# Cross attentions: the score product of queries and keys in three rounded terms in place of native float32

### Which function is being tuned?

```python
# layer 0
xq = _ada_ln(x_q, t_vec, Wss_q, bss_q)
xkv = _ada_ln(x_kv, t_vec, Wss_kv, bss_kv)
q = (xq @ Wq + bq).reshape(B, Lq, nh, dh)
kv = (xkv @ Wkv + bkv).reshape(B, Lkv, 2, nh, dh)
scores = jnp.einsum('bqhd,bkhd->bhqk', q, k) / jnp.sqrt(jnp.float32(dh))
attn = jax.nn.softmax(scores, axis=-1)
out = jnp.einsum('bhqk,bkhd->bqhd', attn, v).reshape(B, Lq, H)
return x_q + (out @ Wp + bp)
# layer 1, after the self-attention
xc = _ln(x, normc_w) * (1 + sc_x) + sh_x
qc = (xc @ cq_W).reshape(b, s, H, HD)
kc = (cond_tokens @ ck_W).reshape(b, LC, H, HD)
vc = (cond_tokens @ cv_W).reshape(b, LC, H, HD)
cross = _attn(qc, kc, vc, cond_kv_mask[:, None, None, :]).reshape(b, s, d) @ co_W
x = x + g_x * cross
```

### Which lines change?

The score product becomes three rounded (fp32r) products: high query by high key, high query by low key, low query by high key. Queries: ScalarE writes the rounded high half straight from PSUM, and VectorE subtracts it from the same PSUM tile for the low half, four times per batch (query_low). Keys: GpSimd splits them once in the prologue; both halves are stored to HBM and loaded per batch. The shifted scores go straight into the probabilities' tile and are exponentiated in place, the attention's high and low halves have five slots in place of two times four, and the mask's row is kept once per batch and repeated for the four heads by its access pattern. The schedule gets the new step query_low after score.

```diff
-        keys = sb("keys", [P, 8, 4 * L])
+        keys = sb("keys", [P, 2, 4 * L])
+        keys_high, keys_low = sb("keys_high", [P, 8, 4 * L], F32R), sb("keys_low", [P, 8, 4 * L], F32R)
+        k.keys_low = nc.dram_tensor("ctx_keys_low", (2, B, NG, P, L), F32).ap()
...
-                sp.wait_ge(k_evac, i + 1)
-                sp.dma_start(k.keys[layer][4 * half:4 * half + 4, m].rearrange("b p t -> p b t"),
-                             keys[:, i % 8, :].rearrange("p (b t) -> p b t", b=4)).then_inc(k_out, 16)
+                sp.wait_ge(k_low, i + 1)
+                for to, part in ((k.keys, keys_high), (k.keys_low, keys_low)):
+                    sp.dma_start(to[layer][4 * half:4 * half + 4, m].rearrange("b p t -> p b t"),
+                                 part[:, i % 8, :].bitcast(F32).rearrange("p (b t) -> p b t", b=4)).then_inc(k_out, 16)
...
             sp.wait_ge(gates_out, 48)
-            sp.wait_ge(k_out, 16 * 16)
+            sp.wait_ge(k_out, 16 * 32)
             sp.wait_ge(v_out, 16 * 2 * len(vtiles))
                 pool.sem_inc(q.sem, q.credit)
+
+            def keys_split(i):
+                pool.wait_ge(k_evac, i + 1)
+                if i == 8:
+                    pool.wait_ge(k_out, 16 * 16)
+                pool.tensor_copy(keys_high[:, i % 8, :], keys[:, i % 2, :]).then_inc(k_high, 1)
+                pool.wait_ge(k_high, i + 1)
+                pool.tensor_tensor(keys_low[:, i % 8, :], keys[:, i % 2, :], keys_high[:, i % 8, :].bitcast(F32), ALU.subtract).then_inc(k_low, 1)
+
             pool.memset(k.ident[:, :], 0.0).then_inc(ident_z, 1)
...
+            for i in range(8):
+                keys_split(i)
+            for i in range(8, 16):
+                keys_split(i)
...
-                    act.wait_ge(k_out, 16 * 8)
+                if n >= 2:
+                    act.wait_ge(k_low, n - 1)
-                    act.activation(keys[:, n % 8, :], acc[n % 2][:, 0:4 * L], ACT.Identity, bias=bk[:, m:m + 1]).then_inc(k_evac, 1)
+                    act.activation(keys[:, n % 2, :], acc[n % 2][:, 0:4 * L], ACT.Identity, bias=bk[:, m:m + 1]).then_inc(k_evac, 1)
-                    act.copy(keys[:, n % 8, :], acc[n % 2][:, 0:4 * L]).then_inc(k_evac, 1)
+                    act.copy(keys[:, n % 2, :], acc[n % 2][:, 0:4 * L]).then_inc(k_evac, 1)
...
-        self.keys_in = count("keys_in", HG, 16)
+        self.keys_in = count("keys_in", 2 * HG, 16)
+        self.query_low = count("query_low", NG)
...
-        queries = [sb(f"queries{n}", [P, NG, S]) for n in range(2)]
-
-        keys = [sb(f"keys{n}", [P, NG, GL]) for n in range(2)]
+        qh, ql = [sb(f"qh{n}", [P, NG, S], F32R) for n in range(2)], [sb(f"ql{n}", [P, NG, S], F32R) for n in range(2)]
+        keys = [[sb(f"keys{n}{x}", [P, NG, GL], F32R) for x in ("h", "l")] for n in range(2)]
-        scores = sb("scores", [P, 4, GL])
-        ah, al = [sb(f"ah{n}", [P, NG, S], F32R) for n in range(2)], [sb(f"al{n}", [P, NG, S], F32R) for n in range(2)]
+        ah, al = sb("ah", [P, NG + 1, S], F32R), sb("al", [P, NG + 1, S], F32R)
-            mask_u8, mask_add, ones = sb("mask_u8", [1, B * L], U8), sb("mask_add", [P, B, HG, L], BF16), sb("ones", [P, P], BF16)
+            mask_u8, mask_add, ones = sb("mask_u8", [1, B * L], U8), sb("mask_add", [P, B, L], BF16), sb("ones", [P, P], BF16)
...
+        def att_slot(g, par):
+
+            return NG if g == 0 and par else g
+
-        def schedule(eng, weights, score, turn, query, query_out, attend, attend_out, norm_in, norm, project, project_out, next_weights):
+        def schedule(eng, weights, score, turn, query, query_out, query_low, attend, attend_out, norm_in, norm, project, project_out, next_weights):
...
                         query_out(b + 1, n // 2 - 1, 1 - par)
-                    if rest == 1 and g >= 0:
+                    if rest == 1 and g >= 0 and g != 1:
                         attend_out(b, g, par)
-                    elif rest == 1 and before:
+                    elif rest == 1 and g < 0 and before:
                         attend_out(b - 1, g + NG, 1 - par)
                     score(b, n, par)
+                    if after and n % 2 == 0 and 2 <= n <= 2 * NG:
+                        query_low(b + 1, n // 2 - 1, 1 - par)
                     if n >= TURN_LAG:
...
                         attend(b - 1, g + NG, 1 - par)
+                    if rest == 1 and g == 1:
+                        attend_out(b, g, par)
                     if after2:
...
                 query_out(0, m, 0)
+                query_low(0, m, 0)
             for n in range(STEPS):
...
-                    sp.dma_start(keys[par][rows, :, r * L:(r + 1) * L],
-                                 k.keys[layer][bass.ds(b, 1)].rearrange("o g p t -> (o p) g t")[rows]
-                                 ).then_inc(c.keys_in.sem, 16)
+                    for to, part in zip(keys[par], (k.keys, k.keys_low)):
+                        sp.dma_start(to[rows, :, r * L:(r + 1) * L].bitcast(F32),
+                                     part[layer][bass.ds(b, 1)].rearrange("o g p t -> (o p) g t")[rows]
+                                     ).then_inc(c.keys_in.sem, 16)
...
-                pool.memset(mask_add[:, :, :, :], 0.0).then_inc(mask_zeroed, 1)
-            for n in range(2):
-                pool.memset(keys[n][:, :, :], 0.0).then_inc(keys_zeroed, 1)
+                pool.memset(mask_add[:, :, :], 0.0).then_inc(mask_zeroed, 1)
+            for place in (*keys[0], *keys[1]):
+                pool.memset(place[:, :, :].bitcast(F32), 0.0).then_inc(keys_zeroed, 1)
...
                 if layer == 0:
-                    act.activation(queries[par][:, m, :], dense[m % 2][:, :], ACT.Identity, bias=bq[:, m:m + 1]).then_inc(c.dense_out.sem, 1)
+                    act.activation(qh[par][:, m, :], dense[m % 2][:, :], ACT.Identity, bias=bq[:, m:m + 1]).then_inc(c.dense_out.sem, 1)
                 else:
-                    act.copy(queries[par][:, m, :], dense[m % 2][:, :]).then_inc(c.dense_out.sem, 1)
+                    act.copy(qh[par][:, m, :], dense[m % 2][:, :]).then_inc(c.dense_out.sem, 1)
 
                 n0 = b + off
-                if n % HG == 0:
-                    act.wait_ge(c.turned.sem, c.turned.at(n0, n + HG - STEPS))
                 act.wait_ge(c.shifted.sem, c.shifted.at(n0, n + 1))
-                act.activation(probs[:, n, :], scores[:, n % 4, :], ACT.Exp, scale=SCALE).then_inc(c.exped.sem, 1)
+                act.activation(probs[:, n, :], probs[:, n, :], ACT.Exp, scale=SCALE).then_inc(c.exped.sem, 1)
 
...
                 act.wait_ge(c.attended.sem, c.attended.at(b + off, g + 1))
-                act.copy(ah[par][:, g, :], att_ps[:, :]).then_inc(c.att_high.sem, 1)
+                if g == 1:
+                    act.wait_ge(c.projected.sem, c.projected.at(b + off - 1, TT))
+                act.copy(ah[:, att_slot(g, par), :], att_ps[:, :]).then_inc(c.att_high.sem, 1)
 
 
 
                 for q in (c.row_max, c.shifted, c.summed,
-                          c.inverted, c.att_low, c.gated):
+                          c.inverted, c.att_low, c.gated, c.query_low):
                     dve.sem_inc(q.sem, q.credit)
                 dve.wait_ge(mask_zeroed, 1)
-                dve.tensor_scalar(mask_add[0:1, :, :, :], mask_u8[:, :].rearrange("p (b t) -> p b t", b=B).unsqueeze(2).broadcast_to([1, B, HG, L]),
+                dve.tensor_scalar(mask_add[0:1, :, :], mask_u8[:, :].rearrange("p (b t) -> p b t", b=B),
                                   BIG16, -BIG16, ALU.mult, ALU.add).then_inc(mask_done, 1)
...
                 n0 = b + off
-                raw, out = heads4(score_ps[n % 2][:, 0:GL]), heads4(scores[:, n % 4, :])
+                raw, out = heads4(score_ps[n % 2][:, 0:GL]), heads4(probs[:, n, :])
+                if n % HG == 0:
+                    dve.wait_ge(c.turned.sem, c.turned.at(n0, n + HG - STEPS))
                 dve.wait_ge(c.scored.sem, c.scored.at(n0, n + 1))
-                dve.wait_ge(c.exped.sem, c.exped.at(n0, n - 3))
                 dve.tensor_reduce(mx[:, n % 2, :], raw, AX_X, ALU.max).then_inc(c.row_max.sem, 1)
...
             def attend_out(b, g, par):
+                place = att_slot(g, par)
                 dve.wait_ge(c.att_high.sem, c.att_high.at(b + off, g + 1))
-                dve.tensor_tensor(al[par][:, g, :], att_ps[:, :], ah[par][:, g, :].bitcast(F32), ALU.subtract).then_inc(c.att_low.sem, 1)
+                dve.tensor_tensor(al[:, place, :], att_ps[:, :], ah[:, place, :].bitcast(F32), ALU.subtract).then_inc(c.att_low.sem, 1)
+
+            def query_low(b, m, par):
+                high = qh[par][:, m, :].bitcast(F32)
+                dve.wait_ge(c.dense_out.sem, c.dense_out.at(b + off, 5 + m))
+                if layer == 0:
+                    dve.scalar_tensor_tensor(ql[par][:, m, :], dense[m % 2][:, :], bq[:, m:m + 1], high, ALU.add, ALU.subtract).then_inc(c.query_low.sem, 1)
+                else:
```

(40 more changed lines are left out.)

### Where does the old version spend its time?

How to read it: one execution, slowest core, us unless ns; L and a number is a source line. 1 busy time by engine, 2 the same in 40 slices (tenths; PEclk the granted TensorE clock), 3 DMA queues, 4 the chain that set the end, 5 groups by cost and what they waited for, 6 DMA issues and landing times. The chain is left out here.

```text
span 2653.0 us, 45332 instructions
## 1 busy us (share of the span) xinstructions
PE 2468.6 (93%) x13712; PEld 1838.1 (69%) x13712; DVE 1588.8 (60%) x4096; ACT 1247.1 (47%) x2692; POOL 1003.9 (38%) x1234
## 2 busy tenths in 40 slices
PE   7789999868999999999998789999899999999997
PEld 4357677556776767667675467776678888888886
DVE  3168788656667666667676377778544434443442
ACT  1155555328787777878777355455331111111110
POOL 0024444346666566666665324444301101110111
PEclk9889999889999999999999899999999999999998
DMA  9511122233233332423333011313231101100110
GB/s 276 153 66 58 62 93 79 94 99 102 68 89 81 92 100 60 113 66 93 80 105 112 22 59 65 102 63 107 85 118 52 52 0 51 51 29 22 51 36 16
DMA packets 129476, 207.42 MB, mean 78 GB/s; under 512 B 39903, under 2 KB 40672, under 8 KB 129264
## 3 DMA queue, kind: packets, MB, share of 16 engines
q1 hardware_dynamic: 119023, 171.36, 22.0%
q0 software_dynamic: 10240, 33.56, 3.4%
HBM read 115.87 MB, written 38.65 MB: 58 GB/s over the span
## 5 line engine op out<-in xcount | busy, mean ns | idle before, releaser
L1467 DVE CUSTOM_DVE_ANT_0 s_scores<-s_ps_score,s_mask_add 128x512 f32<-128x512 f32 x512 | 333.4, 685 | 257.2 <-PE s_ps_score L1547 247.1
L1342 POOL TENSOR_SCALAR s_probs<-s_probs,s_inv 128x512 f32<-128x512 f32 x512 | 350.0, 697 | 266.5 <-DVE s_inv L1474 265.6
L1383 ACT ACTIVATE s_probs<-s_scores,s_low_score 128x512 f32<-128x512 f32 x512 | 366.8, 721 | 88.8 <-DVE s_low_score L1467 68.3
L1392 ACT COPY s_probs_t<-s_ps_turn 128x512 f32<-128x512 f32 x512 | 272.3, 583 | 129.6 <-PE s_ps_turn L1557 129.5
L1726 ACT ACTIVATE m_hid<-m_ps_hid,m_b 128x512 f32<-128x512 f32 x128 | 88.3, 690 | 508.8 <-PE m_ps_hid L104 472.4
L859 POOL TENSOR_TENSOR x_probs<-x_probs,x_inv 128x308 f32<-128x308 f32 x256 | 198.4, 778 | 330.8 <-DVE x_inv L972 329.1
L1557 PEld LDWEIGHTS s_ps_turn<-ident,s_probs 128*128 128x128 f32 x2048 | 232.8, 142 | 109.7 <-POOL s_probs L1342 51.4
L1557 PE MATMUL s_ps_turn<-ident,s_probs 128*128 128x128 f32 x2048 | 273.2, 277 | 29.2 <-ACT s_probs_t L1392 23.4
L1755 DVE CAST m_hh<-m_hid 128x512 fp32r<-128x512 f32 x128 | 57.0, 445 | 358.5 <-ACT m_hid L1726 358.5
L910 ACT ACTIVATE x_probs<-x_scores 128x308 f32<-128x308 f32 x256 | 118.0, 461 | 326.9 <-DVE x_scores L982 326.6
L104 PE MATMUL m_ps_hid<-k_xh,k_w 128*128 128x512 f32 x768 | 250.8, 392 | 2.7 <-ACT m_hid L1726 1.5
(11 more groups left out here) (163 smaller groups left out, 5125.1 us busy)
## 6 DMA issues: line engine op xcount, KB each, us to landing
s_stack<-s_high_part SPq DMA_DIRECT2D x512, 64.0 KB, 2.0
x_after_cross<-k_res POOLq DMA_DIRECT2D x64, 256.0 KB, 2.4
norm_x<-x_after_cross SPq DMA_DIRECT2D x16, 1024.0 KB, 7.9
s_stack<-s_with_cos SPq DMA_DIRECT2D x256, 64.0 KB, 2.0
k_res<-x_after_cross SPq DMA_DIRECT2D x16, 1024.0 KB, 6.1
p_w<-L_xcond_adaLN_W SPq DMA_DIRECT2D x9, 1024.0 KB, 14.2
norm_x<-x SPq DMA_DIRECT2D x8, 1024.0 KB, 5.3
k_res<-x SPq DMA_DIRECT2D x8, 1024.0 KB, 5.3
```

What stands on the lines that cost most here:

```text
L1342: pool.tensor_scalar(tile, tile, inv[:, n % PR:n % PR + 1], 0.0, ALU.mult, ALU.add).then_inc(probs_done.sem, 1)
L1383: act.activation(probs[:, n % PR, :], scores[:, n % 2, :], ACT.Exp, bias=low_score[:, n % PR:n % PR + 1], scale=-1.0, accum_out=sums[:, n ...
L1392: act.copy(probs_t[:, r, 2 * i:2 * i + 2, :], turn_ps[i][:, :].rearrange("p (c n) -> p c n", c=2)).then_inc(turned_out.sem, 1)
L1467: dve.tensor_tensor_reduce(scores[:, n % 2, :], score_ps[n % 2][:, :], mask_add[:, 2 * half + n % 2, :], 1.0, BIG, ALU.add, ALU.min, low_s ...
```

### How long did it take before?

| | |
|---|---|
| time before | 2654.33 us, median of 3 runs (2652.72 to 2658.65) |
| profiled execution | 2654.66 us, span 2653.0 us |
| mean granted TensorE clock | 0.973 |
| busy: TensorE / weight loads | 2468.6 us (93%) / 1838.1 us (69%) |
| busy: VectorE / ScalarE / GpSimd | 1588.8 us (60%) / 1247.1 us (47%) / 1003.9 us (38%) |
| TensorE, native score products of both layers | 512 passes (two per product), 183.9 us busy |
| VectorE idle just before the maximum of a score, in 200 to 500 us, for want of the score | 11.6 us |

### What did the forecast say?

TensorE was taken to bound the cross attentions; 23 us saved on scores, less 9 for VectorE subtractions and 2 for key splits and transfers, gave 12 us less: 2642 us, between 2622 and 2664.

### Did it help?

Change in run time: +1.1%.

The kernel after the change takes 2684.75 us, median of 4 runs (2682.02 to 2686.47), against 2653.52 us before: ratio 1.0113, 95% interval 1.0096 to 1.0131. It is 31 us slower; the forecast was 12 us faster.

The account below looks back on a forecast made before the run.

Parts of the forecast that it names:

- TensorE sets the pace in the steady stretches: In the two cross attentions TensorE was taken as the bound: busy 99% of a steady stretch, VectorE 83%.
- Three terms hold TensorE for 0.43 us where the native product held it for 0.52 us: Cross-attention scores: three rounded 308-column terms at an estimated 0.145 us each, saving 0.09 us a score.
- 23 us in all from this: Cross attentions: 0.09 us saved on each of 256 score products, 23 us in all.
- The 64 subtractions take 44 us of VectorE and cost a fifth, 9 us: VectorE's packed cross-attention steps: 64 query low halves at 0.69 us; most should hide, 9 us charged.
- the prologue's key splits and the doubled key transfers run beside other work; I give them 2 us: GpSimd's key splits in the prologue and the doubled key transfers: overlapped with other work, 2 us charged.
- The way named for the other side, VectorE's lag stopping TensorE for all 44 us: Cross attentions: VectorE's subtractions stop TensorE for all 44 us, ending at 2677 us; chance of slower 0.20.

### Why was the prediction wrong?

The main cause of the measured outcome, 31 us slower, lies outside the scores' steady stretches. The change doubled the key stores of the prologue, in rows of 308 bytes, which delayed the first query product of layer 0 (the first cross attention) from 136.8 to 156.7 us; and it put the low halves of the first batch's queries ahead of the second batch's norm on VectorE, which lengthened the start of the two cross attentions by 8.1 and 9.1 us. With the norm put first and the low halves' stores left out (the high halves loaded in their place, so a changed computation), the kernel took 2650.88 us in place of 2684.75; with the norm first and all halves stored in rows of 1232 bytes, 2650.28 us, beside 2651.88 us for the kernel before on that chip. So even with both causes mended the change gained nothing that can be told from noise.

- **TensorE sets the pace in the steady stretches: right in layer 1, not wholly in layer 0.** From 300 to 400 us, in layer 0, it was busy for 97 of 100 us in the kernel after, VectorE for 86. But in the kernel with the norm first and no stores of low halves, two batches of layer 0 took 89.0 us, as in the kernel before: TensorE was busy for 2.0 us less and idle for 2.0 us more.
- **Three terms hold TensorE for 0.43 us where the native product held it for 0.52 us: right.** Measured 0.43 us in layer 0. In layer 1, with the mask's product, a score took 0.57 us where it had taken 0.65. With the norm first, and the low halves' stores and the VectorE subtractions left out, the batch period fell by 1.4 us in layer 1, the full 16 scores, and by 0.8 us in layer 0, where TensorE was idle for 0.6 us a batch in place of 0.3.
- **23 us in all from this: too large.** The 23 us count every score. With the norm first and without the low halves' stores and the subtractions, the whole kernel took 2639.91 us, 13.4 us less than the kernel before. The stretches from the first score of each cross attention to the next stage were 7.1 and 3.2 us shorter, and in layer 0 some 3 us of that are a VectorE pause of 3.87 us that the trace of the kernel before shows once. From its first score to the third norm factor that GpSimd computes in it, layer 1 was even 5.4 us longer in that kernel than before, at a granted clock of 0.86 where the kernel before had 1.00; no run takes that stretch apart.
- **The 64 subtractions take 44 us of VectorE and cost a fifth, 9 us: near in size, and in part by luck, as no row gave the fifth.** Leaving them out of the kernel with the norm first and no stores of low halves gained 11.0 us. The packed steps hid most of them, but not evenly: layer 0, whose scores have no mask product, paid 0.8 us a batch, all that the three products brought there, and layer 1 paid 0.1 us; 2.6 us were at layer 0's start. One of them took 0.75 us with the bias and not 0.69.
- **The step that failed: "the prologue's key splits and the doubled key transfers run beside other work; I give them 2 us".** The splits did, the stores did not: leaving out the low halves' stores alone gave back 18.3 us, and 12.2 us in the kernel with the norm first. There was no idle time of the DMA engines for them to run in: the engines' busy tenths were 9 from 35 to 85 us already in the kernel before, with slices of 85 to 109 GB/s at the key stores. The 16 further stores pushed back what came behind them: the slots that GpSimd waits for, which cost TensorE a wait of 7.1 us, and the last weight block (a wait of 8.8 us in place of 1.7).
- **The step that was missing: the start of the stage.** Only the steady batch was costed. In the startup each engine works off one batch's queries and then the next one's norm, and a step that VectorE did not have there made it wait for TensorE four times before it could begin the norm. Moving eight norm steps ahead of the queries took the kernel from 2684.75 to 2663.03 us, of which 15 us are in the two starts by the traces.
- **The way named for the other side, VectorE's lag stopping TensorE for all 44 us, was not it.** The time was outside the range on that side, but by two causes that this sum did not hold; the subtractions cost 11.0 us, not 44.

The Trainium skill says in "DMA: Bandwidth & Descriptors", under "Why small descriptors are slow (HBM only)", that each packet carries a fixed overhead of about 3 cycles on the engine's internal bus. For a row of 308 bytes, 10 beats of 32 bytes, an estimate from that page is 3 of 13 cycles, 23% lost. The traces agree with the direction and not with the size: the stretches with 308-byte rows ran at 73 to 113 GB/s with full engines, those with 1232-byte rows among the same loads at 273 to 357 GB/s. The measurement decides: the first query product came 20 us later with the doubled stores.

### What carries over to other kernels?

Cost a change at its edges as well as in its loop: the prologue that prepares its operands, and the first round of each stage, where the order of an in-order engine has no slack and a small step that waits for another engine holds up everything behind it. Before adding transfers "on the side", read the DMA's busy tenths and its GB/s together: here full engines at a quarter of the rate of the neighbouring slices meant short rows, and the layout with longer rows was worth 12.8 us (2663.03 to 2650.28), more than the mended change gained over the kernel before. A saving per product multiplied by all products is an upper bound: the engine may spend what it saves waiting, as TensorE did in layer 0. And look for a single pause before two mean periods are compared; one of 3.87 us made layer 0's mean batch look 0.6 us slower before the change than it was.

### What did the runs show of the hardware?

- The rate of the DMA engines followed the layout of the rows. With full engines the slices of the key stores moved 73 to 113 GB/s in rows of 308 bytes, and 273 to 357 GB/s, among loads, in rows of 1232 bytes. A store of the high halves landed 5.2 us after its issue in the median in the long rows, in place of 9.2 us (norm first) and 11.1 us (the kernel after) in the short ones.
- Idle time of TensorE cost twice in the prologue. After a wait of 8.80 us the same eight products took 5.94 us at a granted clock of 0.60, where they took 3.62 us at 1.00 after a wait of 1.72 us: part of them ran at the lower of the two levels, 1.2 GHz. In the first stretch of layer 1's scores the granted clock was 0.94 (1561 to 1622 us) where the kernel before had 1.00 (1530 to 1586 us).
- The self-attention, whose code is the same, took 935.8 us and not 939.8 us, from its first score to the next stage's first query product, and 933.7 to 936.1 us in every kernel with the new product. What brings these 4 us was not tried and stays open.
